# A four-network transformer kernel: last layer's first norm from the centred rows of the norm before it, and a later quantised context

## The chip, the cores and the metric

The kernel runs on the 8 cores of one Trainium2 chip. Each core takes one half of one of the four batches as its output; the other half of the batch is computed on it too, up to the keys and values of the last self-attention, so that no core talks to another. The metric is the device time of the slowest core, in microseconds.

## The reference

`x` is (4, 512, 128), the context (4, 77, 128), both float32. Four small networks follow each other; all have 16 heads of 8 channels and a context of 77 rows:

```python
x = L0(x, ctx)   # x += selfattn(ln1 x); x += crossattn(ln2 x, ctx); x += geglu(ln3 x)
x = L1(ctx, x)   # x = ln1(x + selfattn x); x = ln2(x + crossattn(x, ctx)); x = ln3(x + relu-ff x)
x = L2(x, ctx)   # x = ln(x + crossattn(x, ctx)) * ln_gamma + ln_beta
x = L3(x, ctx)   # quantised: h1 = ln1(x); x += attn(h1, h1); h2 = ln2(x); x += attn(h2, ctx); x += geglu(ln3 x)
```

In L3 the queries, keys, values and probabilities of both attentions are rounded to 8-bit steps:

```python
def _fq(x, delta, zp, n_bits):
    xi = round(x / delta) + zp
    return (clip(xi, 0, 2**n_bits - 1) - zp) * delta
```

So the output of L2 is a norm (`L2n`), and the first thing that L3 does with it is another norm (`L3n1`). Apart from that the L2 output is needed once more, as the residual of L3's first attention.

## The kernel before

Activations lie with the 128 channels on the partitions and rows along the free axis. A core's batch is two streams of 256 rows (`STREAMS`, index s); stream 0 is the half that the core writes out. In the last network only stream 0 goes on behind the keys and values, in two tiles of 128 rows (`TILES`, index u).

`plan()` (L371 on) lists every step with its engine, its estimated time and the steps it comes after: `layer_norm`, `added_norm`, `prepare`, `self_attention`, `cross_attention`, `quantised_self`, `quantised_cross`, `feed_forward`. `schedule()` (L726 on) puts them in order: again and again it takes, of the steps that can start soonest, the one with the longest way to the end of the program plus an entry of the table `LEAD`, one number for each kind of step and stream. The order found is each engine's queue; a queue is worked off strictly in order. PSUM banks are given out in the same pass. Where the plan sees TensorE idle, the kernel puts fillers, matmuls of `mean_weights` with itself, in front of the next product (`emptied`, L1174).

A norm is: a product with the centring matrix I - 1/128 (`center`, L1197), a square (ScalarE, L1475 or L1478), a product with 1/128 (`variance`, L1206), `rstd` (ScalarE, Ln then Exp, L1483 and L1486) and `normalise` (VectorE, two instructions: L1658 and L1662, or L1665 and L1668, or L1653 and L1656). In a norm that follows an addition (`CENTRED`) the centring product of x and the output projection with centred weights (`project_n`, L1303) add up in one bank. For three of these norms (`FOLDED`) the next projection takes the centred rows themselves: VectorE copies them out of the bank (`centred_copy`, L1713) while the variance is on its way, and the result is multiplied by rstd afterwards (L1729). `L2n` is not among them: its `normalise` is followed by the `center` of `L3n1`. `RS`, where rstd is kept, has one place per stream; `XQ` (`cross_queries`) holds the queries of the exact cross-attentions.

The work in the order of time: network 0's self-attention about 20 to 75 us, its cross-attention and feed-forward to 120, network 1's self-attention to about 165, its other parts and network 2 to 245, `L2n` and `L3n1` and the quantised keys and values to 254, then `quantised_self` to 300 and `quantised_cross` with the feed-forward, tile by tile, to the end.

The context's keys and values for all four cross-attentions are made in `context_keys`, as soon as the weights are there. For L3c these are two products (L1240, L1233), `context_integers` (VectorE, L1621, L1624, L1627), `mask_k` (GpSimd, L1120) and `context_v` (VectorE, L1770, L1773, four of L1777). They are first read at 290 us. Self-attention's row maxima are VectorE's L1801; `max_hi` (L1839) casts eight maxima per row to bf16.

## Time and profile before

| | us |
|---|---|
| median of 3 runs | 329.2 (328.58 to 329.29) |
| profiled execution | 328.8 |
| its span, slowest core (core 2) | 327.0 |
| spans of the others | 324.7 to 326.8 |

| engine, core 2 | busy us | share of the span | instructions |
|---|---|---|---|
| TensorE, matmul | 305.6 | 93% | 2736 |
| TensorE, weight load | 199.4 | 61% | 2736 |
| VectorE | 256.8 | 79% | 527 |
| ScalarE | 236.2 | 72% | 510 |
| GpSimd | 69.4 | 21% | 116 |

PE is TensorE's matmul, PEld its weight load, DVE VectorE, ACT ScalarE, POOL GpSimd. A row of a timeline gives start, duration, engine, line, operation, output and inputs with their sizes, and how many were merged; in brackets stands how long the engine was idle before and what released it. Starts of instructions that follow one another on VectorE or ScalarE can overlap the end of the one before by some 0.1 us. The chain of waits is followed back from the last instruction; "issue" is time in which nothing that the profile shows was waited for. Of TensorE's busy time 50.8 us are the fillers of L1174.

### The profile page before, as it was taken

To read this page: it belongs to the slowest core of one execution; us is meant where nothing else is said; L and a number is where in the kernel's file an instruction comes from. 1 tells how busy PE (TensorE), PEld (TensorE's weight loads), DVE (VectorE), ACT (ScalarE), POOL (GpSimd) and SP (SyncE) were. 2 spreads that over 40 slices of the span, in tenths; PEclk is the share of its full clock that TensorE was granted. 3 is DMA by queue.
4 is the path that set the end of the run, shared out by engine and by line. 5 is a ranking of instruction groups with operands and counts; after the bars stand their busy time and mean duration, and the time that the engine had idled before them with its cause. 6 is when DMAs were issued, how large, how long until landed. Compare 5 with 4: busy or idle time off the path is not lost.

```text
span 327.0 us, 7753 instructions; the slowest of 8 cores (324.7 to 327.0 us)
## 1 busy us (share of the span) xinstructions
PE 305.6 (93%) x2736; PEld 199.4 (61%) x2736; DVE 256.8 (79%) x527; ACT 236.2 (72%) x510; POOL 69.4 (21%) x116
## 2 busy tenths in 40 slices
PE   8987999999999999999999999999998899988986
PEld 7864333345766876644344666677677676656776
DVE  2799999998883686999986886483729788998763
ACT  2675688688368778478889647767772588998685
POOL 9193012230000000000000000000000456676240
PEclk9999999999999999999999999999999889999999
DMA  6880000000000000000000000000000000000000
GB/s 130 235 290 2 0 3 2 3 0 2 2 2 2 0 2 0 2 2 3 0 3 2 2 0 2 1 2 0 2 1 2 0 2 1 2 2 1 3 2 16
DMA packets 3252, 5.95 MB, mean 18 GB/s; under 512 B 784, under 2 KB 1936, under 8 KB 3216
## 3 DMA queue, kind: packets, MB, share of 16 engines
q1 hardware_dynamic: 3216, 5.46, 6.0%
q8 instruction: 24, 0.39, 0.5%
q14 instruction: 12, 0.10, 0.1%
HBM read 5.33 MB, written 0.13 MB: 17 GB/s over the span
## 4 chain that ended last, share of the span: by engine, by line
PE 51%; DVE 38%; issue 6%; ACT 4%; POOL 0%; DVEq 0%; POOLq 0%
DVE neg_max L1801 18%; PE banks L1263 7%; PE banks L1382 6%; PE banks L1174 5%; PE banks L1271 5%; PE banks L1250 4%; PE banks L1303 4%; PE banks L1407 3%; PE banks L1366 2%; PE banks L1197 2%; DVE L0s_terms L1815 2%; PE banks L1206 2%; PE banks L1216 2%; DVE neg_max L1898 2%; PE banks L1279 2%
## 5 line engine op out<-in xcount | busy, mean ns | idle before, releaser
L1543 ACT ACTIVATE probs<-banks 128x512 f32<-128x512 f32 x128 | 69.7, 594 | 23.3 <-PE banks L1366 22.3
L1801 DVE TENSOR_REDUCE neg_max<-banks 128x2 f32<-128x1024 f32 x64 | 74.9, 1215 | 2.9 <-PE banks L1330 2.9
L1174 PE MATMUL banks<-mean_weights 128*128 128x128 f32 x314 | 50.8, 297 | 1.9 <-POOL complement L1076 1.2
L1174 PEld LDWEIGHTS banks<-mean_weights 128*128 128x128 f32 x314 | 43.5, 203 | 10.1 <-issue 6.8
L1127 POOL TENSOR_TENSOR hidden<-hidden,out_sums 128x256 f32<-128x256 f32 x10 | 7.3, 728 | 166.4 <-ACT out_sums L1556 166.4
L1382 PE MATMUL banks<-probs,v_ones 128*32 128x256 f32 x512 | 39.4, 390 | 0.0
L1584 ACT ACTIVATE probs<-banks,neg_max_scaled,quant_scalars 128x512 f32<-128x512 f32 x32 | 24.6, 777 | 7.4 <-POOL neg_max_scaled L1142 7.4
L1263 PE MATMUL banks<-identity,cross_scores 128*77 128x128 f32 x144 | 25.3, 279 | 0.2
L1149 POOL TENSOR_SCALAR probs<-probs,prob_reciprocals 128x512 f32<-128x512 f32 x32 | 21.8, 695 | 8.3 <-DVE prob_reciprocals L1906 8.0
L1705 DVE TENSOR_REDUCE neg_max<-banks 128x8 f32<-128x616 f32 x24 | 19.0, 792 | 3.7 <-PE banks L1250 3.6
L1263 PEld LDWEIGHTS banks<-identity,cross_scores 128*77 128x77 f32 x144 | 17.8, 147 | 6.5 <-issue 2.1
L1407 PE MATMUL banks<-identity,probs 128*128 128x128 f32 x128 | 20.8, 294 | 0.7 <-DVE L0s_terms L1815 0.5
L1898 DVE TENSOR_REDUCE neg_max<-banks 128x2 f32<-128x1024 f32 x16 | 19.4, 1220 | 1.4 <-PE banks L1396 1.4
L1366 PE MATMUL banks<-L1s_terms 50*128 50x256 bf16 x128 | 19.6, 273 | 0.8 <-ACT probs L1543 0.6
L1366 PE MATMUL banks<-L0s_terms 50*128 50x256 bf16 x128 | 18.8, 273 | 1.1 <-ACT probs L1543 0.4
L1535 ACT ACTIVATE probs<-banks 77x512 f32<-77x512 f32 x32 | 17.8, 588 | 2.1 <-PE banks L1263 1.9
L1382 PEld LDWEIGHTS banks<-probs,v_ones 128*32 128x32 f32 x512 | 10.8, 108 | 13.7 <-issue 12.2
L1407 PEld LDWEIGHTS banks<-identity,probs 128*128 128x128 f32 x128 | 15.6, 151 | 4.5 <-DVE L0s_terms L1815 1.9
L1250 PE MATMUL banks<-context_key_blocks,cross_queries 64*128 64x308 f32 x96 | 17.2, 452 | 0.8 <-DVE cross_scores L1707 0.3
L1528 ACT ACTIVATE cross_scores<-cross_scores 128x616 f32<-128x616 f32 x18 | 12.9, 716 | 5.2 <-DVE cross_scores L1707 5.2
L1366 PEld LDWEIGHTS banks<-L0s_terms 50*128 50x128 bf16 x128 | 6.7, 94 | 13.8 <-ACT probs L1543 11.4
L1366 PEld LDWEIGHTS banks<-L1s_terms 50*128 50x128 bf16 x128 | 7.0, 94 | 13.2 <-ACT probs L1543 10.6
(178 smaller groups left out, 630.4 us busy)
## 6 DMA issues: line engine op xcount, KB each, us to landing
weights<-weights_in SPq DMA_DIRECT2D x3, 512.0 KB, 10.8
weights<-weights_in SPq DMA_DIRECT2D x3, 256.0 KB, 10.2
weights<-weights_in SPq DMA_DIRECT2D x1, 704.0 KB, 8.2
weights<-weights_in SPq DMA_DIRECT2D x1, 448.0 KB, 11.4
weights<-weights_in SPq DMA_DIRECT2D x2, 192.0 KB, 7.3
term_rows<-term_rows_in SPq DMA_DIRECT2D x4, 96.0 KB, 3.9
weights<-weights_in SPq DMA_DIRECT2D x1, 320.0 KB, 11.1
x<-x_t SPq DMA_DIRECT2D x2, 128.0 KB, 2.6
```

What stands on the lines that cost most here:

```text
L1149: nc.gpsimd.tensor_scalar(r, r, qrec[:, u, PAIR * n + e:PAIR * n + e + 1], MAGIC, ALU.mult, ALU.add).then_inc(*mark("int_rounded", args))
L1174: nc.tensor.matmul(banks[:, place, 0:128], mean_w[:, :], mean_w[:, :], start=True, stop=True)
L1250: i = nc.tensor.matmul(banks[:, p.place[kind, args] + b, 0:CHUNK], XQ[r, s, 128 * u:128 * u + 128], k, start=True, stop=True)
L1263: i = nc.tensor.transpose(bank((kind, args))[0:CTX, S * j + 128 * u:S * j + 128 * u + 128], E[:, n:n + CTX], ident[:, :])
L1366: i = nc.tensor.matmul(bank((kind, args))[:, S * b:S * b + S], terms(a, "k", h, ROWS)[:, 128 * kt:128 * kt + 128], terms(a, "q", h, ROWS)[ ...
L1382: i = nc.tensor.matmul(half(("pv_bank", (a, s, pair)))[VW * j:VW * j + VW, :], v_tile(a, kt)[:, GROUP * g + j, :], (head_probs(args, j) if ...
L1407: i = nc.tensor.transpose(bank((kind, args))[:, 128 * kt:128 * kt + 128], P[:, unit(u, n) % PROB_SLOTS, k:k + 128], ident[:, :])
L1543: nc.scalar.activation(P[:, p.place["probs", (a, s, g, kt)], SEQ * e:SEQ * e + SEQ], bank(("score_t", args)), ACT.Exp, scale=SCALE[a]).the ...
L1584: nc.scalar.activation(P[:, m % PROB_SLOTS, SEQ * e:SEQ * e + SEQ], banks[:, p.place["int_score", args[:3]] + e, :], ACT.Exp, scale=quant( ...
L1705: nc.vector.tensor_reduce(m, scores, AX.X, ALU.max, negate=True).then_inc(*mark("x_max", args))
L1801: nc.vector.tensor_reduce(nmax[:, ATTENTIONS.index(a), s, u, h:h + PAIR], banks[:, place:place + PAIR, :], AX.X, ALU.max, negate=True).the ...
L1898: nc.vector.tensor_reduce(nmax[:, ATTENTIONS.index(a), 0, u, pair_heads(n)], banks[:, place:place + PAIR, :], AX.X, ALU.max, negate=True). ...
```

## The change

Three things.

1. `L2n` becomes one of the norms with a centred copy, and `L3n1` is built by a new function, `twice_normed`: its centring product takes that copy, with the centring matrix scaled by L2's gain (`scaled_center`, made once on GpSimd), VectorE multiplies the product by `L2n`'s rstd into `XQ` (`rescale`), and the centred bias of L2 is added inside the square and inside `normalise`. For stream 1 `L2n`'s `normalise` is not made any more; for stream 0 it stays, as the residual, and the rstd of `L3n1` waits for it since both use the same place.
2. The steps of L3c's context start at 95 us or later in the plan (`QUANT_CONTEXT`).
3. `LEAD` has other numbers throughout, and entries for the new steps.

The diff without the table, its essentials:

```diff
-FOLDED_NORMS = {n: a for a, n in FOLDED.items()}
+FOLDED_NORMS = (*FOLDED.values(), "L2n")
+QUANT_CONTEXT = 95.0
@@ plan
-        if n == "L0n2":
+        if n == "L0n2" or n == "L2n" and s:
             return None, None
         return ("norm_out", (n, s)), add("vector", "normalise", n, s, after=[x, copied])
+
+    def twice_normed(s, n, x):
+
+        copied, rstd = folded["L2n", s]
+        x = add("tensor", "center", n, s, ("centred_copy", ("L2n", s)), after=[copied, scaled_center])
+        y = add("vector", "rescale", n, s, after=[x, rstd])
+        y = add("scalar", "square", n, s, after=[y])
+        y = add("tensor", "variance", n, s, after=[y])
+        y = add("scalar", "rstd", n, s, after=[y, last_norm[s]])
+        return ("norm_out", (n, s)), add("vector", "normalise", n, s, after=[y, last_norm[s]])
...
         for a in CROSS:
+            start = QUANT_CONTEXT if a in QUANT else start
             x = add("tensor", "context_k", a, start=start)
...
+    scaled_center = add("gpsimd", "scaled_center", start=30.0)
...
-        stacked += prepare("L3s", s, layer_norm(s, "L3n1", x[s]))
+        last_norm[s] = x[s][1]
+        stacked += prepare("L3s", s, twice_normed(s, "L3n1", x[s]))
@@ product_place
+    if kind == "center" and args[0] == "L3n1":
+        return dense(kind, args[0]), args[:2], ("rescale", args[:2])
@@ gpsimd
+                    elif kind == "scaled_center":
+                        pool.wait_ge(vectors_loaded, 16)
+                        pool.wait_ge(*at("center_load", ()))
+                        nc.gpsimd.tensor_scalar(center_l2[:, :], center[:, :], col(LAYER_NORMS["L2n"][0]), None,
+                                                ALU.mult).then_inc(*mark("scaled_center", ()))
@@ tensor, center
+                        if n == "L3n1":
+                            pe.wait_ge(*at("scaled_center", ()))
-                        i = nc.tensor.matmul(half((kind, (n, s))), center[:, :], mine(X, kind, (n, s)) if n in CENTRED else source(src),
+                        i = nc.tensor.matmul(half((kind, (n, s))), center_l2[:, :] if n == "L3n1" else center[:, :], mine(X, kind, (n, s)) if n in CENTRED else source(src),
@@ scalar, square and rstd
+                        if args[0] == "L3n1":
+                            nc.scalar.activation(mine(SQ, kind, args), XQ[:, args[1], :], ACT.Square,
+                                                 bias=centred_bias("L2n")).then_inc(*mark("squared", args))
...
+                        if args == ("L3n1", 0):
+                            act.wait_ge(*at("norm_out", ("L2n", 0)))
@@ vector, normalise and rescale
-                            nc.vector.scalar_tensor_tensor(scaled, half(("center", args)), centred_col(CENTRED[n]),
+                            nc.vector.scalar_tensor_tensor(scaled, XQ[:, s, :] if n == "L3n1" else half(("center", args)),
+                                                           centred_bias("L2n") if n == "L3n1" else centred_col(CENTRED[n]),
                                                            mine(RS, kind, args), ALU.add, ALU.mult).then_inc(
+                    elif kind == "rescale":
+                        n, s = args
+                        dve.wait_ge(*at("centered", args))
+                        dve.wait_ge(*at("rstd", ("L2n", s)))
+                        nc.vector.tensor_tensor(XQ[:, s, :], half(("center", args)), RS[:, s, :], ALU.mult).then_inc(
+                            *mark("rescale", args))
```

## Rows read from the trace of the kernel before

**Rows 1.** The page, part 4: the chain that ended last, shares by engine

```profile
PE 51%; DVE 38%; issue 6%; ACT 4%; POOL 0%; DVEq 0%; POOLq 0%
```

**Rows 2.** The cores: span and mean granted clock

```profile
core 0: 325.3 us, clock 1.000
...
core 2: 327.0 us, clock 0.995
```

**Rows 3.** Stages, core 2: length; busy us of PE, PEld, DVE, ACT, POOL; clock, DMA, GB/s

```profile
20.00:68.00 48.00, 43.76 (x450) 19.58 (x450) 47.28 (x75) 34.35 (x66) 12.72 (x18) 1.00 0.08 27
68.00:120.00 52.00, 51.01 (x387) 34.86 (x386) 38.85 (x79) 37.48 (x73) 4.28 (x7) 1.00 0.00 1
254.00:262.00 8.00, 6.97 (x43) 5.40 (x41) 5.99 (x14) 4.99 (x13) 3.91 (x8) 0.87 0.00 0
262.00:286.00 24.00, 22.70 (x250) 16.09 (x249) 21.19 (x44) 21.67 (x51) 15.24 (x28) 0.97 0.01 2
```

**Rows 4.** The chain that ended last, 8 to 32: start us, us, what

```profile
19.99 0.35 DVE context_v_rounded L1770
...
20.66 0.53 DVE v_integers L1777 x4
...
25.74 1.43 DVE max_columns L1839
```

**Rows 5.** The line of the cast: duration ns min/median/max, first and last start

```profile
L1839 DVE CAST max_columns<-neg_max x16: 176/185/1421, 25.7 to 170.2; 128x8 bf16<-128x8 f32 x16
```

**Rows 6.** Timeline of GpSimd: start us, us, engine, line, operation [idle before]

```profile
22.53 2.39 POOL L1115 TENSOR_TENSOR context_key_blocks<-context_keys,head_of_row 128x616 f32<-128x616 f32 x2
24.87 2.25 POOL L1120 TENSOR_TENSOR context_k_masked<-context_integers,head_of_row 128x1232 bf16<-128x1232 bf16 x1
...
241.17 0.73 POOL L1127 TENSOR_TENSOR hidden<-hidden,out_sums 128x256 f32<-128x256 f32 x1 [11.09 <-ACT out_sums L1556]
```

**Rows 7.** Timeline of TensorE, 10 to 24

```profile
17.91 0.57 PE L1240 MATMUL banks<-context,weights 128*128 128x77 f32 x4
...
20.25 0.61 PE L1330 MATMUL banks<-L0s_terms 48*128 48x512 bf16 x4
```

**Rows 8.** The chain at the first maximum of the quantised attention: core 2, then core 0

```profile
254.57 1.14 DVE neg_max L1898
...
253.96 1.14 DVE neg_max L1898
```

**Rows 9.** Timeline of VectorE, near 98 and 240 to 254

```profile
98.82 0.42 DVE L1865 TENSOR_TENSOR hidden<-banks,out_sums 128x256 f32<-128x256 f32 x1 [2.19 <-ACT out_sums L1556]
...
240.76 0.48 DVE L1658 SCALAR_TENSOR_TENSOR normed<-banks,centred_vectors,rest 128x256 f32<-128x256 f32 x1
241.28 0.77 DVE L1662 TENSOR_SCALAR x<-normed,vectors 128x256 f32<-128x256 f32 x1
...
245.15 0.48 DVE L1665 SCALAR_TENSOR_TENSOR normed<-banks,vectors,rest 128x256 f32<-128x256 f32 x1 [2.77 <-ACT rest L1486]
...
246.56 0.41 DVE L1662 TENSOR_SCALAR x<-normed,vectors 128x256 f32<-128x256 f32 x1
...
252.17 0.48 DVE L1621 TENSOR_SCALAR rest<-banks,quant_scalars 128x256 f32<-128x256 f32 x1 [0.27 <-PE banks L1216]
```

**Rows 10.** Timeline of ScalarE, 239 to 250

```profile
239.91 0.42 ACT L1486 ACTIVATE rest<-rest 128x256 f32<-128x256 f32 x1
...
241.42 0.42 ACT L1556 ACTIVATE out_sums<-out_sums 128x256 f32<-128x256 f32 x1
242.90 0.38 ACT L1478 ACTIVATE rest<-banks 128x256 f32<-128x256 f32 x1 [1.06 <-PE banks L1197]
...
247.83 0.38 ACT L1478 ACTIVATE rest<-banks 128x256 f32<-128x256 f32 x1 [1.82 <-PE banks L1197]
```

**Rows 11.** VectorE by line and form: busy us, mean ns, idle before

```profile
L1713 DVE TENSOR_SCALAR normed<-banks,centred_vectors 128x256 f32<-128x256 f32 x6 | 2.9, 479 | 6.5 <-ACT rest L1475 6.5
...
L1729 DVE TENSOR_TENSOR cross_queries<-banks,rest 128x256 f32<-128x256 f32 x6 | 2.5, 415 | 2.9 <-ACT rest L1486 2.9
```

More of the change, by code:

```diff
@@ L172 @@
                "turn_cross": 0.45, "cross_times_v": 0.14},
-    "vector": {"normalise": 0.85, "weight_mean": 0.5, "vectors_centred": 0.12, "row_max": 1.15, "mask_q": 0.23, "identity": 0.16, "out_sums": 0.35, "out_scale": 0.4, "max_hi": 0.2, "max_mid": 0.2, "q_max": 0.62, "centred_copy": 0.35, "fold_bias": 0.13, "x_q": 0.56, "x_max": 1.54, "x_moved": 0.62, "values": 0.6,
+    "vector": {"normalise": 0.85, "weight_mean": 0.5, "vectors_centred": 0.12, "row_max": 1.15, "mask_q": 0.23, "identity": 0.16, "out_sums": 0.35, "out_scale": 0.4, "max_hi": 0.2, "max_mid": 0.2, "q_max": 0.62, "centred_copy": 0.35, "rescale": 0.36, "fold_bias": 0.13, "x_q": 0.56, "x_max": 1.54, "x_moved": 0.62, "values": 0.6,
                "context_v": 0.3, "integers": 1.2, "context_integers": 0.6, "int_max": 1.25, "int_moved": 0.61, "cross_moved": 0.6,
@@ L179 @@
                "context_k": 0.2, "spread_k": 0.655, "spread_q": 0.655},
-    "gpsimd": {"weight_centred": 1.2, "fold_weight": 0.6, "clear_values": 2.4, "context_blocks": 1.2, "out_scale": 0.7, "mask_q": 0.4, "mask_k": 2.3, "int_bias": 0.3, "int_round": 0.78, "cross_round": 1.27},
+    "gpsimd": {"weight_centred": 1.2, "fold_weight": 0.6, "scaled_center": 0.6, "clear_values": 2.4, "context_blocks": 1.2, "out_scale": 0.7, "mask_q": 0.4, "mask_k": 2.3, "int_bias": 0.3, "int_round": 0.78, "cross_round": 1.27},
     "sync": {}}
@@ L186 @@
 CHOICE = 0.05
-LEAD = {('load', 2): -46.5, ('load', 3): -49.0, ('load', 5): 122.6, ('load', 6): -69.5, ('load', 7): 4.3,
-        ('load', 8): 310.9, ('load', 9): -41.6, ('load', 10): 20.3, ('identity',): 15.5, ('center_vectors',): -240.7,
-        ('vectors_centred',): -48.1, ('weight_mean', 'L1s'): -424.7, ('weight_centred', 'L1s'): -38.6,
[119 rows of a table removed]
-        ('down', 'L3', 0): -0.9, ('ff_add', 'L3', 0): 11.7, ('store', 0, ('x_add', ('L3', 0))): 50.3,
[11 rows of a table removed]
-        ('store', 1, ('x_add', ('L3', 1))): 23.2}
+LEAD = {('load', 2): 16.6, ('load', 3): 101.6, ('load', 4): 5.4, ('load', 5): 18.5, ('load', 6): -27.4,
+        ('load', 7): -0.6, ('load', 8): 27.1, ('load', 9): -144.6, ('load', 10): -4.3, ('center_vectors',): 52.5,
+        ('vectors_centred',): 294.8, ('weight_mean', 'L1s'): -183.4, ('weight_centred', 'L1s'): -259.4,
[4 rows of a table added]
+        ('weight_mean', 'L3c'): -28.0, ('weight_centred', 'L3c'): 55.6, ('scaled_center',): -140.4,
[116 rows of a table added]
+        ('hidden', 'L3', 0): 106.5, ('down', 'L3', 0): 277.6, ('store', 0, ('x_add', ('L3', 0))): -175.5,
[10 rows of a table added]
+        ('ff_add', 'L3', 1): 120.5, ('store', 1, ('x_add', ('L3', 1))): 129.8}
 X_LOADED, WEIGHTS_LOADED, FIRST_LOADS_ISSUED = (4.9, 5.7), (6.0, 14.3), 5.5
@@ L608, in plan @@
         centred[a] = add("gpsimd", "weight_centred", a, after=[y])
-    folded, folds = {}, {}
+    folded, folds, last_norm = {}, {}, {}
+    scaled_center = add("gpsimd", "scaled_center", start=30.0)
     for a in FOLDED:
@@ L888, in build @@
         center = sb("centering", [128, 128], F32)
+        center_l2 = sb("scaled_centering", [128, 128], F32)
         mean_w = sb("mean_weights", [128, 128], F32)
@@ L954, in centred_col, with centred_bias @@
             name = OUT_BIAS[a] if a in OUT_BIAS else FF_BIAS[a][1]
+            return CVEC[:, V_AT[name]:V_AT[name] + 1]
+        def centred_bias(n):
+            name = LAYER_NORMS[n][1]
             return CVEC[:, V_AT[name]:V_AT[name] + 1]
@@ L1471, in _ @@
                     if kind == "square":
-                        act.wait_ge(*at("centered", args))
-                        if args[0] in CENTRED:
+                        act.wait_ge(*at("rescale" if args[0] == "L3n1" else "centered", args))
+                        if args[0] == "L3n1":
+                            nc.scalar.activation(mine(SQ, kind, args), XQ[:, args[1], :], ACT.Square,
+                                                 bias=centred_bias("L2n")).then_inc(*mark("squared", args))
+                        elif args[0] in CENTRED:
                             act.wait_ge(*at("vectors_centred", ()))
```

2 lines of the change are left out of this document (1 added, 1 removed), and 260 rows, old and new, of the table LEAD.

## The prediction

> **What bounds the kernel now.** I read the cores first, then the page, then the stages. The profiled execution took 328.8 us; its slowest core spans 327.0, so 1.8 us lie around the span; the median of the three runs is 329.2, 0.4 above it. Core 2 ends 1.7 us behind core 0 and has a mean clock below 1.000 (core 7 reads the same way) [rows 2]. The chain that ended last is 51% TensorE and 38% VectorE [rows 1], so the bound changes by stage. In the first self-attention (20 to 68 us) VectorE is busy 47.28 of 48 us; in the first network's cross-attention and feed-forward (68 to 120) TensorE is busy 51.01 of 52 and VectorE only 38.85 [rows 3]. So a microsecond of VectorE is worth a microsecond before 68 and next to nothing from 68 to 120; for TensorE it is nearly the reverse. The third place is the passage from network 2 to network 3 (about 240 to 254), where the two streams' norms are a chain of short steps and VectorE is where it ends [rows 8, 9].
>
> **Part A, the quantised context leaves the start.** The step makes two TensorE products (L3c key and value), three VectorE instructions for the keys, six for the values, and one GpSimd multiplication, mask_k (L1120). Its DMAs don't move: the context and weights are loaded as before, and no other queue gets a wait.
> - What it costs today, first place. The chain goes through the values' VectorE instructions: L1770 starts at 19.99 and the last L1777 ends at 21.19, and there the first row maximum starts [rows 4]. That is 1.2 us. But its score products, two steps of four matmuls, start at 20.25 and take 0.61 [rows 7], so the maximum could have started at about 20.6 at the earliest with TensorE as it is; that alone is 0.6. The key and value products of L3c stand in the queue in front of the spreads and scores; four matmuls of their kind take 0.57 [rows 7], so some 0.4 of TensorE goes too, and the scores may come earlier. Bounds 0.3 (another wait takes over) to 1.2; I take 0.6, as the row of the scores says it directly.
> - Second place. At 25.74 the chain has a VectorE cast of eight elements that takes 1.43 [rows 4]; its line has a median of 0.185 and one such maximum in sixteen [rows 5]. It ends at 27.16; GpSimd's mask_k runs from 24.87 for 2.25, to 27.12 [rows 6]. The cast has been held until GpSimd was done. With mask_k gone the cast takes its median: 1.42 less 0.19 is 1.24 us. Its cover: the GpSimd multiplication before it ends at 24.92 (22.53 and 2.39, [rows 6]), and if VectorE arrives 0.6 earlier, at about 25.1, it is still behind that end. Bounds 0.8 to 1.24; taken 1.24. VectorE is full until 68, so what is won at 27 arrives at 68.
> - What it costs in the new place. The step may start at 95 at the earliest. The VectorE instructions go where it is idle, 2.19 us before 98.82 for example [rows 9]. Mask_k goes to an idle GpSimd. The two products are some 0.4 us of TensorE in a stage where it is the chain; it is idle for 0.99 us of it [rows 3], and a product that falls there costs nothing. Bounds 0 and 0.57 (four such matmuls, [rows 7]); taken 0.4.
> - A is worth 0.6 + 1.24 - 0.4 = 1.4 us.
>
> One rule of the Trainium skill bears on this. By the SBUF page (SBUF — State Buffer, "Who interferes with whom") GpSimd and a VectorE instruction in a two-port mode, or with two SBUF inputs against a GpSimd read, take one port pair as an exclusive lock, and the second to start is held for the whole of the first. The cast agrees with it to 0.04 us. The rule also speaks against the change: mask_k can hold a VectorE instruction at its new place just as well, as the first rival has it.
>
> **Part B, the first norm of the last network centres the centred rows.** Before, the chain per stream is: rstd of L2n, normalise (two VectorE instructions), centring product, square, variance, rstd, normalise. After: a copy of the centred rows (VectorE) and the product with the scaled matrix run beside L2n's variance and rstd, then one multiplication (rescale), then the square. The scaled matrix is one GpSimd instruction at 30 us or later, on an engine that is mostly idle there; 0.
> - Stream 0 now: rstd of L2n ends at 240.33 [rows 10]; the normalise is at 240.76 and 241.28, its second half taking 0.77 against 0.41 for the same line at 246.56 [rows 9], while GpSimd's out_scale runs from 241.17 for 0.73 [rows 6]; the product behind it lets the square start at 242.90 [rows 10], and the norm's own normalise starts at 245.15 [rows 9]. After: rescale in the place of the first half, 0.41 by the line of its twin [rows 11], from 240.8 to 241.3. The square may have to stand behind two reciprocals of stream 1 that end at 241.84 [rows 10], and no longer behind the product. From square to normalise is now 245.15 - 242.90 = 2.25 [rows 9, 10]; from 241.4 or 241.85 that is 243.65 or 244.1. Earlier by 1.05 to 1.5; more if the reciprocals' and norm's order suits. I take 1.4.
> - L2n's own normalise stays for stream 0, as the residual needs it: 0.83 us that must be done before the next rstd overwrites its input. It has VectorE's hole of 2.77 us in front of 245.15 [rows 9]. Cost 0 as long as it lies there. It is also the one new wait that can bite: ScalarE's rstd of L3n1, stream 0, waits for it, and behind that rstd stand stream 1's square and rstd, for which TensorE and then VectorE wait. If the normalise is queued late on VectorE, its 0.83 goes onto both streams' paths. (TensorE's new wait for the scaled matrix is met some 200 us before.)
> - Stream 1 now: the square starts at 247.83, 1.82 after ScalarE's last work before it, which is the rstd [rows 10], so at 246.01. After: rescale 0.41 and two handovers, 0.55. So 1.27 is gone from this stream's latency. But from 245.15 to the first maximum of the quantised attention at 254.57 [rows 8] VectorE is nearly without a gap (the waits for TensorE in it come to one of 0.27 [rows 9]), and for stream 1 the change takes away 0.48 + 0.41 [rows 9] and adds a copy and a rescale, 0.48 + 0.41 [rows 11]: nothing. What this stage gains is therefore the earlier start (1.4) and the idle time in it that stream 1's shorter latency closes, that 0.27. I take 0.3 with it.
> - B is worth 1.4 + 0.3 = 1.7 us. Bounds: 0 (stream 0 isn't served earlier, and VectorE's work is what it was) and 2.5. From 254.57 on every step follows from that maximum, and all of the gain passes to the end.
>
> **The rest of the diff** is a new table of priorities for the planner, which changes the order of instructions on every engine, in every stage. Nothing in the trace prices it. Its scale is the part of the chain in which nothing waits, 6% [rows 1], and the fillers; I give it 0 with 1.2 us either way.
>
> **Sum.** 328.8 - 1.4 - 1.7 = 325.7 for the profiled execution; with the 0.4 that the median lies above it, half taken, 325.9.
>
> **Rivals.**
> 1. Mask_k holds the chain at its new place. The stage from 95 to 120 has normalises and query additions from SBUF to SBUF whose result TensorE waits for; in front of such a one mask_k costs up to 2.25 less the usual time, about 2.0, against the 1.24 won. For it: the cast of today. Against it: VectorE is idle a quarter of this stage, mostly next to 98. The sum then has 2.0 less: 325.9 + 2.0 = 327.9. Chance 0.08.
> 2. Part B gives nothing: the order leaves stream 0's rescale, square or normalise behind work of stream 1, and VectorE, whose work is the same, ends as late as now. For it: the two reciprocals that stand there today. Against it: VectorE's hole of 2.77 us. 325.9 + 1.7 = 327.6. Chance 0.14.
> 3. The low clock at the entry of the quantised attention goes away. Today the clock is 0.87 from 254 to 262 and 0.97 from 262 to 286 on core 2 [rows 3], after a stretch of waits, and 1.000 on core 0. Core 2 loses 8 x 0.13 + 24 x 0.03 = 1.8 us of full speed and ends 1.7 behind core 0 [rows 2]; 0.6 of that is there at the first maximum, 254.57 against 253.96 [rows 8], so 1.1 is the clock. With fewer waits before 254 no core may fall, and the slowest core gains 1.1: 324.8. Chance 0.15, as new gaps may as well open elsewhere.
> 4. The new order gives all back: the orders of two self-attentions and the tail lose what A and B win; 329.0, no change. Chance 0.08.
> 5. Slower: a gap that the new order opens on TensorE puts its clock at the lower of its two levels (1.2 of 2.4 GHz) for a long stretch in front of work that TensorE bounds, on at least one core. By the same rows, 1.8 us of lost full speed cost 1.1, so it takes more than 3.1 x 1.8 / 1.1 = 5.1 us, that is 10 us at the lower level, to eat the gain; 15 us of it make it 328.8 - 3.1 + 4.6 = 330.3. For it: two cores fell today. Against it: they fell for about 3.6 us only. Chance 0.07.
>
> **How the numbers follow.** The forecast, 325.9, has the remaining 0.48, with 324.7 to 327.1 as its own range. The range for 8 in 10 leaves out rivals 4 and 5 and takes in the other three, from rival 3's 324.8 with 0.9 of the order's 1.2 below it to rival 1's 327.9 with 0.3 above: 323.9 to 328.2. A measurement of this kernel can tell 0.2% from no change, 0.7 us. Faster: the forecast and rivals 1, 2 and 3, 0.48 + 0.08 + 0.14 + 0.15 = 0.85, less 0.02 for an order that costs rivals 1 and 2 their small rest: 0.83. Same: rival 4, 0.08, and half of that 0.02: 0.09. Slower: rival 5, 0.07, and the other half: 0.08.
>
> **What would show it.** A: no cast of L1839's line above 0.3 us near 25; the first row maximum at about 20.6; the first self-attention ends some 1.8 us earlier; mask_k after 95, and no VectorE instruction of over its usual length beside it. B: rescale within 0.1 us behind rstd of L2n or behind the product; stream 0's last normalise at about 1.4 us less than 245.15 once A is taken off; the first maximum of the quantised attention 1.7 us less than 254.57, A taken off too. The sum is wrong if the distance from that maximum to the end isn't today's 72.4 us, or if a stage that neither part touches (120 to 225) has another length: that would be the new order.

## The result and the profile after

| | before | after |
|---|---|---|
| median, us | 328.58 (327.29 to 329.29, 9 executions) | 326.72 (from 326.25, 9 executions) |
| profiled execution, us | 328.8 | 326.38 |
| ratio | | 0.9945, 95% interval 0.9928 to 0.9961 |

One of the nine after was disturbed (349.95, the cores of one die at a lower clock) and is left out of the comparison; the other eight have a median of 326.58. The change gives 0.55%, about 1.9 us. The forecast was 325.9 (range 323.9 to 328.2): 1.0% under the 329.2 that it started from, 0.8% under the 328.58 of nine executions. The page of the kernel after, first line of its part 4, stands against [rows 1]:

```profile
PE 54%; DVE 36%; issue 5%; ACT 3%; POOL 0%; DVEq 0%; POOLq 0%
```

The cores, to be held against [rows 2]:

```profile
core 0: 323.9 us, clock 0.995
...
core 5: 324.6 us, clock 0.995
```

Before, two cores of eight had a mean clock under 1.000 and ended 1.5 to 1.7 us behind core 0; now all eight have it. The stages of core 5 (same columns as [rows 3]):

```profile
20.00:68.00 48.00, 45.22 (x462) 20.02 (x463) 46.98 (x69) 35.67 (x70) 12.51 (x20) 1.00 0.07 26
68.00:120.00 52.00, 51.07 (x386) 35.67 (x384) 39.74 (x93) 36.79 (x73) 5.57 (x6) 1.00 0.01 2
...
254.00:262.00 8.00, 6.92 (x47) 4.76 (x46) 6.34 (x12) 6.93 (x18) 5.12 (x10) 1.00 0.00 0
...
306.00:308.00 2.00, 1.76 (x14) 1.77 (x15) 0.90 (x4) 2.00 (x12) 1.71 (x3) 0.93 0.00 0
308.00:310.00 2.00, 2.00 (x11) 1.85 (x10) 1.26 (x3) 1.29 (x6) 1.79 (x4) 0.50 0.00 0
310.00:312.00 2.00, 2.00 (x18) 2.00 (x18) 1.51 (x6) 1.58 (x3) 1.43 (x3) 0.72 0.00 0
```

The low clock within 254 to 286 of [rows 3] is gone here, and a new one is at 308. To see where the time went I took, for one core of each kernel, the ends of the twenty rstd steps (ScalarE), counted from the first (`L0n1`, stream 0), so that the arrival of the loads drops out. Core 0 before against core 0 after; the last column is the difference:

| point | before | after | gained |
|---|---|---|---|
| first row maximum starts | 11.43 | 10.64 | 0.79 |
| rstd L0n2, stream 0 | 61.32 | 59.62 | 1.70 |
| rstd L0n3, stream 0 | 93.75 | 91.85 | 1.90 |
| rstd L1n3, stream 0 | 207.94 | 206.37 | 1.57 |
| rstd L2n, stream 0 | 230.65 | 229.55 | 1.10 |
| rstd L3n1, stream 0 | 235.44 | 232.80 | 2.64 |
| first maximum of the quantised attention | 244.80 | 242.88 | 1.92 |
| rstd L3n2, tile 1 | 292.31 | 290.44 | 1.87 |
| last VectorE instruction | 314.21 | 313.00 | 1.21 |

**The start.** VectorE of core 5, then GpSimd, against [rows 4 to 6]:

```profile
20.36 4.62 DVE L1842 TENSOR_REDUCE neg_max<-banks 128x2 f32<-128x1024 f32 x4 [0.38 <-PE banks L1359]
25.01 0.40 DVE L1880 CAST max_columns<-neg_max 128x8 bf16<-128x8 f32 x1
25.44 0.32 DVE L1883 TENSOR_TENSOR max_columns<-neg_max,max_columns 128x8 bf16<-128x8 f32 x1
```

```profile
24.18 1.19 POOL L1132 TENSOR_SCALAR weights<-weights,vectors 128x128 f32<-128x128 f32 x2
25.34 0.60 POOL L1127 TENSOR_SCALAR scaled_centering<-centering,vectors 128x128 f32<-128x128 f32 x1
...
98.48 2.25 POOL L1147 TENSOR_TENSOR context_k_masked<-context_integers,head_of_row 128x1232 bf16<-128x1232 bf16 x1 [8.31 <-DVE context_integers L1661]
```

The value steps are gone from in front of the row maximum, and the cast takes 0.40 in place of 1.42; `mask_k` stands at 98.48. What is left of the hold comes from the folded weight (0.21 on the cast) and from the new scaled matrix (0.12 on the subtraction).

**The passage.** VectorE of core 5 after, against [rows 9]:

```profile
239.69 0.42 DVE L1749 TENSOR_TENSOR cross_queries<-banks,rest 128x256 f32<-128x256 f32 x1 [1.79 <-ACT rest L1520]
...
240.37 0.70 DVE L1687 SCALAR_TENSOR_TENSOR x<-normed,vectors,rest 128x256 f32<-128x256 f32 x1
...
242.51 0.48 DVE L1692 SCALAR_TENSOR_TENSOR normed<-cross_queries,centred_vectors,rest 128x256 f32<-128x256 f32 x1 [0.65 <-ACT rest L1520]
243.03 0.41 DVE L1697 TENSOR_SCALAR normed<-normed,vectors 128x256 f32<-128x256 f32 x1
243.36 0.48 DVE L1754 TENSOR_SCALAR normed<-banks,centred_vectors 128x256 f32<-128x256 f32 x1
244.43 0.48 DVE L1811 TENSOR_SCALAR hidden<-banks,quant_scalars 128x256 f32<-128x256 f32 x1 [0.59 <-PE banks L1253]
...
245.69 0.42 DVE L1749 TENSOR_TENSOR cross_queries<-banks,rest 128x256 f32<-128x256 f32 x1
...
252.55 2.35 DVE L1939 TENSOR_REDUCE neg_max<-banks 128x2 f32<-128x1024 f32 x2
```

TensorE at that place:

```profile
243.27 0.67 PE L1235 MATMUL banks<-rest,mean_weights 128*128 128x256 f32 x2 [0.21 <-ACT rest L1507]
243.78 0.61 PE L1253 MATMUL banks<-weights,normed 128*128 128x128 f32 x4
```

And ScalarE, the second half of stream 1's rstd of `L2n` and its next square:

```profile
244.49 0.42 ACT L1520 ACTIVATE rest<-rest 128x256 f32<-128x256 f32 x1
246.14 0.51 ACT L1503 ACTIVATE rest<-cross_queries,centred_vectors 128x256 f32<-128x256 f32 x1 [1.23 <-DVE cross_queries L1749]
```

Rescale (L1749), norm and copy are there. But VectorE now waits 0.59 us for stream 0's value product (L1253), which stands behind stream 1's variance (L1235). That variance comes only when stream 1 does. And behind the value steps stands stream 1's rescale (245.69), 0.78 us after that stream's rstd has ended (244.91).

**The tail.** TensorE of core 5 after, and then of core 0 before:

```profile
306.24 0.49 PE L1332 MATMUL banks<-hidden,centred_weights 128*128 128x128 f32 x2 [2.35 <-DVE hidden L1956]
...
306.78 2.77 PE L1201 MATMUL banks<-mean_weights 128*128 128x128 f32 x16
309.44 0.76 PE L1235 MATMUL banks<-rest,mean_weights 128*128 128x128 f32 x2
```

```profile
305.67 0.39 PE L1303 MATMUL banks<-hidden,centred_weights 128*128 128x128 f32 x2
306.76 2.94 PE L1174 MATMUL banks<-mean_weights 128*128 128x128 f32 x24 [0.70 <-ACT cross_scores L1605]
310.72 0.46 PE L1206 MATMUL banks<-rest,mean_weights 128*128 128x128 f32 x2 [1.02 <-ACT rest L1475]
```

The new order puts `int_out` of tile 0 (L1956) behind all four `cross_max`; TensorE waits 2.35 us, its fillers are 16 in place of 24, and the clock goes to its lower level, 0.50, between 305 and 308 on every core. No part of the change needs this: it comes from the new table.

### The profile page after: what moved, and what is told of

It is laid out like the page before. It is cut to its first block, busy times and chain, and to the rows that moved or that the text cites. A ratio compares the mean times of both kernels' runs of the same rounds, so it can differ in the third digit from the quotient of the medians.

```text
span 324.6 us, 7725 instructions; the slowest of 8 cores (323.7 to 324.6 us)
## 1 busy us (share of the span) xinstructions
PE 303.4 (93%) x2718; PEld 196.9 (61%) x2718; DVE 256.3 (79%) x529; ACT 236.3 (73%) x510; POOL 69.7 (21%) x117
## 4 chain that ended last, share of the span: by engine, by line
PE 54%; DVE 36%; issue 5%; ACT 3%; POOL 0%; DVEq 0%; POOLq 0%
DVE neg_max L1842 17%; PE banks L1201 7%; PE banks L1411 7%; PE banks L1292 6%; PE banks L1300 5%; PE banks L1279 5%; PE banks L1332 4%; PE banks L1395 3%; PE banks L1235 3%; DVE neg_max L1939 3%; DVE L0s_terms L1856 2%; PE banks L1226 2%; PE banks L1436 2%; PE banks L1373 2%; PE banks L1308 2%
## 5 line engine op out<-in xcount | busy, mean ns | idle before, releaser
L1201 PE MATMUL banks<-mean_weights 128*128 128x128 f32 x296 | 49.2, 301 | 1.2 <-POOL complement L1098 1.2
L1201 PEld LDWEIGHTS banks<-mean_weights 128*128 128x128 f32 x296 | 41.9, 207 | 9.6 <-issue 7.0
L1436 PE MATMUL banks<-identity,probs 128*128 128x128 f32 x128 | 19.6, 279 | 0.8 <-DVE L0s_terms L1856 0.5
L1436 PEld LDWEIGHTS banks<-identity,probs 128*128 128x128 f32 x128 | 14.1, 141 | 5.0 <-DVE L0s_terms L1856 2.2
```

Source lines behind the costliest of these rows:

```text
L1201: nc.tensor.matmul(banks[:, place, 0:128], mean_w[:, :], mean_w[:, :], start=True, stop=True)
L1436: i = nc.tensor.transpose(bank((kind, args))[:, 128 * kt:128 * kt + 128], P[:, unit(u, n) % PROB_SLOTS, k:k + 128], ident[:, :])
```

## The experiments

Each row of this table is over every execution of a kernel that counts in its comparison, and over its eight cores, for a single low clock shows better on cores than on the slowest one. "Full" is the median span of the cores with a mean clock of 0.998 or more, "low" the share of the cores under it.

| kernel | median us | ratio to before | full, us | low |
|---|---|---|---|---|
| before | 328.7 | | 325.2 | 90 of 536 |
| after | 326.6 | 0.9945 [0.9928, 0.9961] | (low ones: 324.1) | 63 of 64 |
| mask_late | 326.86 | 0.9953 [0.9936, 0.9969] | 324.2 | 24 of 80 |
| mask_twice | 328.57 | | 325.2 | 1 of 8 |
| a_only_old | 326.36 | 0.9938 [0.9911, 0.9964] | 324.0 | 13 of 48 |
| b_only_old | 330.25 | 1.0055 [1.0033, 1.0077] | 324.6 | 31 of 56 |
| b_center_late | 328.43 | 1.0003 [0.9986, 1.0021] | 324.8 | 29 of 80 |
| b_start_warm | 328.52 | 0.9993 [0.9980, 1.0007] | 324.8 | 26 of 96 |
| ab_old | 326.18 | 0.9932 [0.9911, 0.9952] | 323.5 | 7 of 48 |
| ab_old_warm | 325.87 | 0.9919 [0.9895, 0.9944] | 323.65 | 0 of 32 |
| out_early | 327.17 | 0.9964 [0.9947, 0.9982] | 323.2 (4 cores) | 76 of 80 |
| tail_warm | 326.13 | 0.9925 [0.9897, 0.9953] | 323.4 | 10 of 32 |
| before_out_late | 328.9 | 1.0017 [0.9992, 1.0042] | 325.2 | 32 of 72 |
| few_warm | 331.09 | | | 8 of 8 |

"Full" leaves out more than the clock's cost, for the cores that fall are not picked evenly. Up to 254 us `before`, `mask_twice`, `before_out_late` and `few_warm` run the same steps. In their four traces nine of 32 cores fell at 259 to 264 us (their granted clock went to 0.50), and these nine reached the first maximum of the quantised attention at 254.24 to 254.57, counted from the start of their own span; none of the other 23 was later than 254.24. On all but one of the nine the first norm itself was that late. So the cores with a low clock end 1.8 us behind the others (327.0 against 325.2 over the 67 executions before), while the clock alone costs 1.1. In the other kernels the core that falls is not always the latest one.

### Is it the hold by GpSimd? mask_late and mask_twice

The kernel before, where in `mask_late` only GpSimd's queue is changed behind `schedule(p)`:

```diff
+    move_step(p, "gpsimd", ("mask_k", "L3c"), ("out_scale", "L0c", 1, 0))   # runs at 90.27 us
```

> The kernel before with one step moved in one queue: GpSimd's mask_k stands behind the out_scale of L0c, stream 0 (about 92 us) instead of at 24.9; nothing else moves. Theory (a lock between GpSimd and VectorE): the cast of max_columns near 25.7 takes 0.19 us instead of 1.43, and everything behind it comes 1.2 us earlier, so core 0 goes from 325.3 to about 324.1; beside mask_k at 92 no VectorE instruction reads from and writes to SBUF alone, so nothing is given back. Rival (the cast is slow because it is the first of its line): it stays at 1.4 us and the time stays within 0.2. Rival (cover): the cast is short but the score products are what is late next, and less than 0.5 us arrives at 68.

In `mask_twice` `mask_k` is made two times, the second 2.29 us long:

```diff
+   nc.gpsimd.tensor_tensor(KQ, kq_int, head_of, ALU.mult)   # once more, waited for
    nc.gpsimd.tensor_tensor(KQ, kq_int, head_of, ALU.mult)
```

> The kernel before with mask_k made twice in a row, the second waiting for the first: 2.25 us more on GpSimd from 27.1 to 29.4, the result is the same. Lock theory: the small VectorE instructions that read and write SBUF alone and come in that stretch (the cast or the subtraction of max_columns near 27.2) are held until 29.4, so one of them takes some 2.2 us more and the span grows by 2 us, to about 327.3 on core 0. First-use theory: no VectorE instruction gets longer, and the span stays at 325.3.

The casts of `mask_late`, line by line as in [rows 5]:

```profile
L1851 DVE CAST max_columns<-neg_max x16: 176/186/190, 25.1 to 168.4; 128x8 bf16<-128x8 f32 x16
```

No long one is left, at the same 25 us. From the first row maximum to the rstd of `L0n2` it takes 48.65 us in place of 49.89: 1.24 less, the price of the prediction to the hundredth. The time of the whole kernel falls by 0.47%. One GpSimd instruction in another place gives most of what the whole change gives.

`mask_twice` cost nothing, where I had expected 2 us. GpSimd, then VectorE:

```profile
24.53 2.25 POOL L1120 TENSOR_TENSOR context_k_masked<-context_integers,head_of_row 128x1232 bf16<-128x1232 bf16 x1
26.86 2.29 POOL L1124 TENSOR_TENSOR context_k_masked<-context_integers,head_of_row 128x1232 bf16<-128x1232 bf16 x1
```

```profile
25.39 1.42 DVE L1843 CAST max_columns<-neg_max 128x8 bf16<-128x8 f32 x1
26.85 0.20 DVE L1846 TENSOR_TENSOR max_columns<-neg_max,max_columns 128x8 bf16<-128x8 f32 x1
26.94 2.35 DVE L1805 TENSOR_REDUCE neg_max<-banks 128x2 f32<-128x1024 f32 x2
```

Between the two the subtraction got in, and all that follows on VectorE under the second mask reads PSUM (banks) and took its usual time. So a long GpSimd multiplication can stand there at no cost, as long as VectorE has nothing to do from SBUF to SBUF beside it.

### The two parts one by one: a_only_old and b_only_old

`a_only_old` is the kernel before with two lines; `b_only_old` is the changed kernel without them and with the old table:

```diff
+QUANT_CONTEXT = 95.0
...
+            start = QUANT_CONTEXT if a in QUANT else start
```

> The kernel before with one part alone: the quantised attention's context keys and values are made from 95 us on; the norms and the table of the order are the old ones. My theory (the hold of the cast by GpSimd's mask is what the start lost, and the two value steps of VectorE in front of the first row max a little more): the cast of max_mid takes 0.2 us in place of 1.42, the first row max to the rstd of L0n2 stream 0 falls by 1.24 us as it did when the mask alone was moved, and the whole kernel is 1.2 to 1.8 us faster, ratio 0.994 to 0.9965. A rival (the mask and the context steps hold something at 95 to 100 us): the gain of the start is there at 70 us and 0.4 to 1.2 us of it is lost by 120 us, ratio 0.997 to 0.999.

> The kernel before with the other part alone: the third layer's last norm hands its centred rows to the last layer's first norm; context keys and values stay at the start, and the table of the order is the old one. My theory after the reading of the two traces: rstd of L2n stream 0 to rstd of L3n1 stream 0 falls from 4.79 us to 3.3, and 0.7 us of this is given back on VectorE before the first row max of the quantised attention (the copy and the rescale of stream 1 stand where one normalise stood), so 0.8 us faster in all, ratio 0.9975. The prediction as put on record (nothing given back): 1.4 to 1.7 us faster, ratio 0.995. A rival (the old table loses it in the order): within 0.3 us of before.

Part A by itself reaches the time of the whole change. Counted from the first rstd (its core 1, against core 0 of the kernel before), the first row maximum is 0.83 earlier, the rstd of `L0n2` 2.08 (so 1.25 more), that of `L0n3` 1.68 (0.40 given back), the end 1.61. The 0.40 is TensorE's: L3c's key products stand ahead of one group of its work and take 0.18, the value products ahead of the next and take 0.22. The mask holds a VectorE instruction at its new place as well. GpSimd, then VectorE, core 1:

```profile
97.28 2.25 POOL L1122 TENSOR_TENSOR context_k_masked<-context_integers,head_of_row 128x1232 bf16<-128x1232 bf16 x1 [7.86 <-DVE context_integers L1629]
...
97.84 1.77 DVE L1775 TENSOR_SCALAR context_v_rounded<-context_v_rounded 77x128 f32<-77x128 f32 x1
```

That step takes 0.26 in the kernel before. The 1.5 us fall into VectorE's idle time: with the products' 0.40 taken off, nothing is missing at `L0n3`. In the changed kernel the value steps stand ahead of the mask, and nothing is held.

Part B by itself is slower. Not by its work: on core 0, at full clock, the rstd of `L2n` to the first quantised maximum takes 13.67 us in place of 14.15, and the end is 0.17 earlier. On cores 6 and 7 the clock fell at 30 us. Windows of core 7 (PE, PEld, DVE, ACT, POOL, clock):

```profile
28.00:30.00 2.00, 1.81 (x14) 1.35 (x14) 2.00 (x4) 0.00 (x0) 0.00 (x0) 1.00 0.00 0
30.00:32.00 2.00, 1.75 (x13) 0.68 (x12) 1.83 (x2) 1.09 (x3) 0.00 (x0) 0.52 0.00 0
...
38.00:40.00 2.00, 2.00 (x14) 0.71 (x12) 0.98 (x2) 0.00 (x0) 0.00 (x0) 0.50 0.00 0
40.00:44.00 4.00, 3.61 (x38) 1.31 (x37) 3.93 (x6) 2.41 (x5) 0.00 (x0) 0.96 0.02 4
```

Ten us at 0.50 cost that core 3.3 us (rstd of `L0n2` at 64.81 against 61.53 on core 0). What stands ahead of it, VectorE, GpSimd and TensorE of core 0:

```profile
26.12 0.31 DVE L1881 TENSOR_TENSOR max_columns<-neg_max,max_columns 128x8 bf16<-128x8 f32 x1
...
26.03 0.60 POOL L1125 TENSOR_SCALAR scaled_centering<-centering,vectors 128x128 f32<-128x128 f32 x1
...
27.60 0.40 PE L1383 MATMUL banks<-identity_bf,max_columns 128*128 128x128 bf16 x4 [1.38 <-DVE neg_max L1840]
```

The mask still holds the cast, and the scaled matrix right behind it holds the subtraction as well, so TensorE waits 1.38 us on every core; before it waited 1.26 or 1.27.

### What lets that clock fall? b_center_late and b_start_warm

Both are `b_only_old` with one edit. The first moves the scaled matrix on GpSimd, the second adds fillers:

```diff
+    move_step(p, "gpsimd", ("scaled_center",), ("out_scale", "L0c", 1, 0))
```

```diff
+    p.warm["turn_max", ("L0s", 1, 0)] = 9      # 4
```

> The second part alone with the old table, as in b_only_old, but the scaled centring matrix is made by GpSimd at 88 to 92 us in place of 26.0 us, right behind the mask. Theory: its 0.60 us at 26.03 held VectorE's subtraction of max_columns (0.31 us in place of 0.20), this made TensorE's wait ahead of the turned maxima 1.38 us in place of 1.26, and that was enough for the clock to fall to 0.5 for 6 to 10 us on some cores; without it the subtraction takes 0.2, the wait 1.26, no core falls at 30 to 44 us, and the time is that of before less 0.5: 327.8 to 328.2 us, ratio 0.998. Rival (the low clock at 30 us came by chance or from the moved steps and not from the 0.11 us): cores still fall at 30 us and the time stays at 330.

> The second part alone with the old table, as in b_only_old (the mask at 24 us and the scaled matrix at 26 us both stay), with the filler products ahead of the first turned maxima raised from 4 steps to 9, so that TensorE works through the 1.38 us that it waited behind the held cast. Theory (the loss of that kernel is the low clock at 30 to 40 us, let in by the wait that the hold on VectorE makes): the wait at 26.7 us is under 0.3 us, no core has a granted clock under 0.95 at 28 to 44 us, the turned maxima stay where they were, and the time is 327.6 to 328.3 us, ratio 0.997 to 0.9995, as each undisturbed core of that kernel shows. Rival (the clock falls there for another reason): cores still fall and the time stays at 330; if the fillers delay the turned maxima, 0.1 to 0.4 us more on every core.

Without the scaled matrix at 26 us the subtraction takes 0.20 and the wait 1.26, and 4 of 80 cores have a mean clock of 0.990 or less, in place of 18 of 56. But one core of the profiled execution still fell at 30 us, so the expectation that none would was wrong. With the fillers, core 0:

```profile
25.41 2.27 PE L1200 MATMUL banks<-mean_weights 128*128 128x128 f32 x18
27.95 0.40 PE L1384 MATMUL banks<-identity_bf,max_columns 128*128 128x128 bf16 x4 [0.26 <-DVE neg_max L1841]
```

The wait is 0.26, no core of 96 is under 0.995, and nothing is later for the fillers. So the 1.7 us that `b_only_old` loses against them is this clock, and the cause is TensorE's wait, which the hold on VectorE makes. The kernel before seems to pay for it too: 19 of its 536 cores have a mean clock of 0.990 or less, and the 17 executions with such a core took 329.3 in the median; of the 208 cores of `mask_late`, `a_only_old`, `ab_old` and `ab_old_warm`, where the mask does not stand there, none has. No trace caught such a core of the kernel before itself. What B itself gives in the old order is 0.35 us on core 0 (end at 313.86, 314.21 before). The slowest core shows none of it: four cores of the profiled execution fell at 258 to 264 us, as two did before, at 1.1 us each.

### The tail: out_early, before_out_late, tail_warm, few_warm

`out_early` is the changed kernel with `int_out` of tile 0 back in front of the second of tile 1's four `cross_max`; `before_out_late` the kernel before with it behind the first `cross_sum` of tile 1. A step of fillers is two products. `tail_warm` is `out_early` and more fillers; `few_warm` the kernel before and fewer:

```diff
+    move_step(p, "vector", ("int_out", "L3c", 0), ("cross_max", "L3c", 1, 1))   # out_early, tail_warm
+    move_step(p, "vector", ("int_out", "L3c", 0), ("x_add", "L3c", 0))          # before_out_late
+    p.warm["variance", ("L3n3", 0)] = 16    # tail_warm: 8 in the changed kernel
+    p.warm["variance", ("L3n3", 0)] = 2     # few_warm: 12 in the kernel before
```

> The changed kernel with one VectorE step moved: int_out of L3c, tile 0, stands in front of the second row maximum of tile 1 instead of behind its sum, as in the kernel before. Theory: TensorE's wait of 2.35 us near 303 (core 0) goes, and with it the stretch of low clock at 306 to 309.6 that all eight cores showed, so the distance from the rstd of L3n2, tile 1, to the end falls from 24.6 to the 23.9 us of the kernel before: 0.7 us less, core 0 at about 323.2. Rival (the low clock has another cause, such as the fillers): TensorE's wait goes, the clock still falls, and the time is that of the changed kernel, 323.9 on core 0.

> The kernel before with the one step moved the other way: int_out of L3c, tile 0, behind the first sum of tile 1, as the changed kernel has it. Theory: TensorE waits some 2.3 us near 305, the clock falls behind it on all cores, and the span grows by 0.7 us (core 0 from 325.3 to 326.0). Rival: the clock stays, the wait is off the chain, and the span stays at 325.3.

> The changed kernel with int_out of tile 0 in front of the fourth cross_max, as before, and the filler products ahead of the variance of L3n3 tile 0 raised from 8 steps to 16 (the kernel before has 12). Theory (TensorE's wait and its few fillers at 305 to 310 us let the clock fall): no core has a granted clock under 0.95 between 304 and 316 us, the rstd of L3n2 tile 1 to the last store's addition falls from 22.56 to about 21.9 us, and the kernel is 0.7 us faster than the changed one: 326.0 us where that has 326.7, ratio 0.992 to the kernel before. Rival (the fillers themselves stand in the way of the centring and output products): the clock stays full, but each product behind them comes 0.4 to 0.9 us later and the time stays at 326.7. Second rival: the clock falls all the same, and fillers were not what it hung on.

> The kernel before with the filler products ahead of the variance of L3n3 tile 0 cut from 12 steps to 2 and nothing else. Theory (the fillers there keep the clock): at 304 to 316 us the granted clock falls to 0.5 to 0.8 for some two us, as it does in the changed kernel, and the stretch from the rstd of L3n2 tile 1 to the end grows by 0.7 to 1.2 us, to 329.5 us in all. Rival (the late int_out and what it delays are needed as well, not the fillers alone): clock full, end within 0.1 us of before or up to 0.2 us earlier.

I first took the 2.35 us wait for the cause. With `out_early` it is gone and the clock falls all the same, only later, on six of eight cores, and costs more there: the cores with a low clock end at 324.8 in the median, those of the changed kernel at 324.1. TensorE and windows of its core 0:

```profile
305.24 2.05 PE L1213 MATMUL banks<-mean_weights 128*128 128x128 f32 x16 [0.77 <-ACT cross_scores L1651]
309.21 0.46 PE L1247 MATMUL banks<-rest,mean_weights 128*128 128x128 f32 x2 [1.92 <-ACT rest L1519]
```

```profile
308.00:312.00 4.00, 2.77 (x17) 2.64 (x18) 3.03 (x9) 2.99 (x8) 3.05 (x6) 0.72 0.00 0
312.00:316.00 4.00, 4.00 (x46) 3.35 (x45) 1.15 (x3) 3.31 (x6) 0.00 (x0) 0.86 0.00 0
```

And `before_out_late` has a wait of 2.22 us at the old place with 24 fillers behind it, and a clock of 1.00 at 304 to 316 us on all eight cores of its trace. (In its other executions seven cores of low clock ended at 326.3 to 326.6, where only one of the kernel before's 90 ends below 326.7, so a fall there on some of them is not ruled out.) The fillers decide far more: `few_warm` with 4 in place of 24 falls on all eight cores, core 3:

```profile
306.16 0.71 PE L1175 MATMUL banks<-mean_weights 128*128 128x128 f32 x4 [0.71 <-ACT cross_scores L1606]
310.13 0.77 PE L1207 MATMUL banks<-rest,mean_weights 128*128 128x128 f32 x2 [3.26 <-ACT rest L1476]
```

```profile
308.00:312.00 4.00, 1.87 (x12) 1.90 (x13) 2.92 (x7) 2.88 (x13) 3.47 (x7) 0.59 0.00 0
312.00:316.00 4.00, 4.00 (x29) 3.58 (x28) 0.77 (x3) 2.94 (x5) 0.46 (x1) 0.55 0.00 0
```

It ends 2.2 us later than before on that core. `tail_warm` with 32 has no core under 1.00 at 304 to 316, and from the rstd of `L3n2` tile 1 to the last VectorE instruction takes 21.88 us in place of 22.56: the 0.7 us that was missing. The one low clock of its profiled execution is at 257 to 261 us. Core 5, which does not fall, and core 6, which does, both have the same wait, 0.95 and 0.96 us (core 5, then the window of core 6):

```profile
254.90 0.59 PE L1438 MATMUL banks<-parts,v_ones 32*128 32x512 bf16 x2 [0.95 <-ACT probs L1631]
```

```profile
258.00:260.00 2.00, 2.00 (x11) 2.00 (x10) 1.33 (x4) 2.00 (x6) 0.94 (x3) 0.50 0.00 0
```

### Both parts with the old table: ab_old and ab_old_warm

`ab_old` is the changed kernel with the table `LEAD` as before. `ab_old_warm` adds:

```diff
+    p.warm["int_score", ("L3s", 0, 2)] = 13     # 10
```

> The changed kernel with the table of the order as it was before: both parts, old table. It tells what the new table is worth. From the two parts alone (core by core, without low clock: the first -1.61 us, the second -0.48 us from the rstd of L2n stream 0 to the first row max of the quantised attention), and with filler products ahead of the variance of L3n3 at 12 steps as before: first row max at or before 10.6 us after the first rstd, the end 2.1 us earlier than before at full clock, no low clock at 304 to 316 us, 326.0 to 326.4 us, ratio 0.992, so 0.3 to 0.7 us faster than the changed kernel. Rival (the new table is needed, the parts get in each other's way in the old one): 326.7 us or more, ratio 0.9945 or above.

> As ab_old, with the filler products ahead of int_score of stack 0, group 2 (at 251.5 us) raised from 10 steps to 13, since TensorE waits 0.95 us behind them and on up to three of eight cores the clock then falls to 0.5 for some two us, at 1.1 us a core. Theory: no core has a granted clock under 0.95 at 248 to 268 us, the slowest core ends with the others, 325.4 to 325.9 us, ratio 0.991. Rival (what lets the clock fall there is another wait, or it is not fillers): some cores still fall, and the time is that of ab_old; if the added products stand in the way, 0.3 us more.

With the old table both parts give 1.82 and 1.89 us on cores 0 and 3, against core 0 before, and the tail has its 24 fillers: 326.18 us. What the new table wins it loses again: at the rstd of `L0n3` it is 0.45 ahead (91.85 against 92.30), at that of `L2n` 0.3 behind (229.55 against 229.25), in the passage it wins 0.35, so at `L3n2` tile 1 they are equal (290.44 and 290.49), and at the end it is 0.6 behind (313.00 and 312.39). With three more filler steps at 251.5 us no core of 32 had a low clock; four executions lay between 325.74 and 325.96. Its interval overlaps that of `ab_old` and of the changed kernel, so 0.3 and 0.7 us are only what the medians say, and even the clocks, 0 of 32 against 7 of 48, would come out so by chance about once in forty times. It has the lowest median of this case.

## Why the prediction was right or wrong

- **A, first place (0.6).** Under-sized: the first row maximum starts 0.79 to 0.83 earlier, not behind the scores as they were but behind scores that themselves come earlier; it waits 0.38 for them. Inside the bounds.
- **A, second place (1.24).** Right, and shown by `mask_late` alone (1.24) and by A alone (1.25). In the changed kernel only 0.91 arrives at 60 us, since GpSimd's folded weight and the scaled matrix, priced at 0, hold the cast by 0.21 and the subtraction by 0.12. Of the 326 VectorE instructions of the kernel before (eight cores) that read PSUM and started beside a working GpSimd none took over 0.06 us more than the median of its kind. Of the 255 that touch SBUF alone 115 did, and 140, reductions and reciprocals among them, did not. The rule of the Trainium skill (SBUF — State Buffer, "Who interferes with whom"), by which a VectorE instruction with at most one SBUF input and outside the two-port modes does not contend with GpSimd, fits the PSUM readers, those under the second mask of `mask_twice` too. Its other half, a hold for the whole of the first instruction, fits the cast beside the mask and not every pair: the subtraction beside the scaled matrix ended 0.19 before GpSimd did, and in `ab_old` the cast beside it was held by 0.20 on six cores and not at all on two.
- **A, new place (0.4 lost).** Right, and by the two products as said: 0.40 in `a_only_old`, from `L0n2` to `L0n3`. In the changed kernel the new order more than hides it (0.20 gained on that stretch). Rival 1 was half there: nothing is held at 98.48, but with the old table the mask holds a value step by 1.5 us, at no cost. A in all: 1.61, forecast 1.4.
- **B, stream 0's chain (1.4).** Right in itself: rstd of `L2n` to rstd of `L3n1` is 3.25 us in place of 4.79, 1.54 less.
- **B, "what this stage gains is therefore the earlier start (1.4) and the idle time".** This is the step that failed. VectorE's work was as I said: from that rstd to the first maximum it is busy 8.61 us before and 8.70 after. But the stretch grew from 9.38 to 10.07 us. I read "VectorE is nearly without a gap" as "VectorE sets the end"; it had a gap of only 0.27 because TensorE's value product came just in time. Start VectorE's work 1.5 us earlier and it runs into the product behind stream 1's variance. Stream 1 sets the end: its rstd of `L2n` to the maximum is 8.47 us before and 7.65 after, and 7.64 in `b_only_old` too. B is worth 0.82 us there; with the old table 0.35 of it goes in stream 1's `L2n` coming 0.35 later. Forecast 1.7. A second term is mis-sized with it: of the 1.27 taken off stream 1's way from rstd to square, only 0.59 came (1.82 to 1.23), since its rescale waited 0.78 in VectorE's queue. This is read from the traces of three kernels; no run puts the value product ahead of that variance.
- **The cover of the scaled matrix ("0").** Wrong without part A: 0.12 us on an instruction of eight elements, and with it the clock of TensorE at 30 us. With A the mask isn't there and the same 0.60 us cost only those 0.12.
- **The new table (0, 1.2 either way).** Inside its bounds: 0.6 lost at the end, in the tail, after gains and losses of 0.35 to 0.75 that even out before it. Rival 5 named the mechanism, a gap that the new order opens and a low clock behind it, with "for a long stretch"; it came as a short one, on every core.
- **Rival 3 (the low clock at 254 goes away, 1.1).** Partly. Of 67 executions of the kernel before, 49 had a core with a low clock, and the 18 without one took 327.4 in the median; of eight of the changed kernel, four had a core whose mean clock was 0.989, below the 0.995 that the tail alone gives, and the other four took 326.4. In the profiled one there was none.

The sum on core 0: 1.57 up to `L1n3`, less 0.47 that the new order loses up to `L2n`, and 0.82 (B), less 0.05, less 0.66 in the tail, is 1.21. The medians are 1.9 apart. Executions without a core that fell at 254 to 268 us are 1.0 apart (327.4 and 326.4), so the other 0.9 goes with that fall, which is rarer now; why it is rarer no run shows. The steps themselves gave 1.2 of the 3.1 us forecast. That the time still fell into the range is in part luck: B was put 0.9 too high and the tail's 0.7 was left out, and the rarer fall, counted only as rival 3, gave some of it back.

Open: why in `tail_warm` one core of eight falls at 257 us and its neighbour with the same waits does not; and why rescale starts 0.46 us behind the end of rstd (239.23 and 239.69) where the norm's own `normalise` follows its rstd within 0.03. No run was made for the second.

## What to carry to other kernels

A tiny instruction with a duration many times its median was worth more here than a rewritten stage: look beside it for a long GpSimd instruction with SBUF on both ends and move that one, and check what small GpSimd work slides into its place. An engine without gaps is not the bound until one has asked which product it would meet if it came earlier; do this for the other stream too. And when an order changes, count the fillers ahead of each long wait of TensorE, for a few products more or less there were worth as much as a whole part of this change.

## What the runs showed of the hardware

- A hold of 1.24 us on VectorE can cost twice: by itself, and by the wait of 1.26 to 1.38 us that it makes on TensorE, behind which the granted clock stood at 0.50 for up to ten us on some cores (3.3 us lost on one). 0.12 us more of wait took such cores from 4 of 80 to 18 of 56.
- Cores that run the same instructions with the same waits part at such a place: some fall and some do not. Before, 90 of 536 cores had a low clock and three of four executions had one at least, so the median of a kernel on eight cores depends on a thing that most single cores never show. In four traces with the same steps it was, to within 0.01 us, the cores that came latest: nine fell that came at 254.24 to 254.57, and 23 did not that came at 254.24 or before.
- The same pair of instructions need not be held on every core: in `ab_old` a cast of eight elements beside the same GpSimd instruction took 0.39 us on six cores and 0.19 on two.
- Fillers that end where the wait ends were free: neither 10 more products at 25 us nor 16 more at 305 us made a later step come later.
